# Running the ternary FFN of a batch inside the cross attention of the next

**Profile.** How to read it: one execution, slowest core, us unless ns; L and a number is a source line. 1 busy time by engine, 2 the same in 40 slices (tenths; PEclk the granted TensorE clock), 3 DMA queues, 4 the chain that set the end, 5 groups by cost and what they waited for, 6 DMA issues and landing times. The chain is left out here.

```text
span 1717.4 us, 21376 instructions
## 1 busy us (share of the span) xinstructions
PE 1306.9 (76%) x6122; PEld 714.4 (42%) x6126; DVE 1271.9 (74%) x2737; ACT 859.1 (50%) x1820; POOL 429.4 (25%) x279
## 2 busy tenths in 40 slices
PE   3777787877778876539997789998998999844432
PEld 1343344344434433439997322532352353241212
DVE  3999999999999997533333679349629817967996
ACT  3888898888988996101111224233314413317440
POOL 2201200310031000030001237126406606724451
PEclk8989989998998998669999889999999999965556
DMA  6667643663375230871111400000000000010001
GB/s 196 183 200 193 179 135 111 178 191 106 112 194 165 99 123 25 303 231 36 37 37 49 150 0 1 13 1 1 13 0 0 0 1 0 0 50 0 0 0 49
DMA packets 101333, 144.31 MB, mean 84 GB/s; under 512 B 8368, under 2 KB 63872, under 8 KB 100864
## 3 DMA queue, kind: packets, MB, share of 16 engines
q1 hardware_dynamic: 95808, 135.49, 26.0%
q0 software_dynamic: 1984, 4.72, 0.9%
q10 hardware_dynamic: 3456, 3.15, 0.5%
HBM read 107.41 MB, written 10.75 MB: 69 GB/s over the span
## 5 line engine op out<-in xcount | busy, mean ns | idle before, releaser
L454 ACT ACTIVATE a_prob<-a_prob,a_neg_max 128x512 f32<-128x512 f32 x512 | 366.7, 718 | 57.3 <-DVE a_neg_max L558 50.1
L558 DVE CUSTOM_DVE_ANT_0 a_prob<-a_bank,a_mask 128x512 f32<-128x512 f32 x512 | 336.0, 675 | 5.4 <-PE a_bank L350 5.4
L350 PE MATMUL a_bank<-a_k_packed,a_q_packed 96*128 96x512 bf16 x512 | 193.2, 411 | 132.7 <-DVE a_neg_max L558 118.2
L1307 ACT ACTIVATE c_prob<-c_prob 128x1024 f32<-128x1024 f32 x128 | 135.3, 1057 | 221.9 <-DVE c_prob L1417 220.8
L576 DVE SCALAR_TENSOR_TENSOR a_attn<-a_prob,a_coef 128x512 f32<-128x512 f32 x256 | 202.3, 790 | 5.4 <-PE a_bank L350 2.7
L359 PE MATMUL a_bank<-ident,a_attn 128*128 128x128 f32 x1024 | 169.8, 291 | 8.6 <-ACT a_attnT L462 8.6
L359 PEld LDWEIGHTS a_bank<-ident,a_attn 128*128 128x128 f32 x1024 | 129.4, 149 | 94.2 <-ACT a_attnT L462 41.8
L1417 DVE TENSOR_SCALAR c_prob<-c_scores 128x1024 f32<-128x1024 f32 x128 | 150.7, 1187 | 20.6 <-PE c_scores L1221 18.0
L1221 PE MATMUL c_scores<-c_qT,c_kT 64*128 64x512 f32 x512 | 141.0, 659 | 24.5 <-DVE c_prob L1417 20.4
L280 POOL TENSOR_TENSOR a_part<-a_rest,a_v 128x512 bf16<-128x512 f32 x32 | 45.5, 1422 | 437.5 <-DVE a_rest L521 437.5
L350 PEld LDWEIGHTS a_bank<-a_k_packed,a_q_packed 96*128 96x128 bf16 x512 | 51.2, 100 | 247.2 <-DVE a_neg_max L558 219.1
(11 more groups left out here) (251 smaller groups left out, 1994.9 us busy)
## 6 DMA issues: line engine op xcount, KB each, us to landing
a_mask<-in_mask_Bx16xSxS_ff_dram SPq DMA_DIRECT2D x64, 1024.0 KB, 5.4
b_w_all<-in_L_ffn_W_dram SPq DMA_DIRECT2D x16, 1024.0 KB, 14.0
a_k_packed<-a_part SPq DMA_DIRECT2D x96, 128.0 KB, 4.4
a_q_packed<-a_part SPq DMA_DIRECT2D x96, 128.0 KB, 5.3
x_sorted<-zeros SPq DMA_DIRECT2D x26, 128.0 KB, 5.6
b_x_slots<-x_sorted SPq DMA_DIRECT2D x26, 128.0 KB, 2.0
b_y_sorted<-b_y_slots ACTq DMA_DIRECT2D x24, 128.0 KB, 1.7
a_oT<-in_ctx_dram SPq DMA_DIRECT2D x4, 512.0 KB, 4.2
```

Of the source, the lines that this page charges most:

```text
L350: pe.matmul(score_ps[n % 4][:, :], q_packed[:, hm, q * P:(q + 1) * P], k_packed[:, hm, :], start=True, stop=True).then_inc(S["scores"], 1)
L454: act.activation(tile, tile, ACT.Exp, bias=neg_max[:, h % 2, q, m:m + 1], scale=-1.0, accum_out=row_sum[:, h % 2, m, q:q + 1]).then_inc(S[ ...
L558: dve.tensor_tensor_reduce(prob[:, h % 2, q, m, :], score_ps[(u * MAPS + m) % 4][:, :], mask[:, h % 2, q, :], -1.0, 3.0e38, ALU.add, ALU.m ...
L1307: act.activation(tile, tile, ACT.Exp).then_inc(S["exp"], 1)
```

**Starting point.**

- time, median of 3 runs (lowest to highest): 1721.62 us (1716.38 to 1723.93)
- profiled execution: its time, its span: 1719.18 us, 1717.4 us
- busy over the span: PE, DVE, ACT, POOL: 76%, 74%, 50%, 25%
- mean granted TensorE clock: 0.886

**Task.**

```python
def _L1_xattn_ref(latents, context, ...):     # 16 heads of 64
    lat = layernorm(latents, ln_l_w, ln_l_b); ctx = layernorm(context, ln_c_w, ln_c_b)
    q = (lat @ Wq)...; k, v = split(ctx @ Wkv)...
    attn = softmax(clip(q k^T * 64**-0.5, -11.0, 11.0))
    return (attn @ v) @ Wo + bo

def _L1_ffn_ref(x, w1, conv_w, conv_b, w2):   # 1024 hidden
    h = bit_linear(x, w1)                     # act_quant(x): 127 / max|x| per token; weights -1, 0, 1
    h = depthwise_conv1d(h, conv_w, conv_b)   # 3 taps along the tokens of one batch
    return bit_linear(silu(h), w2)

x = x + _L0_xattn_ref(_layernorm(x), ctx_1024, ctx_1024, mask, ...)
x = x + _L0_ffn_ref(_layernorm(x), ...)
x = x + _L1_xattn_ref(_layernorm(x), ctx_1024, ...)
x = x + _L1_ffn_ref(_layernorm(x), ...)
```

**Patch.** Cross attention and FFN become one function. While batch b is in its attention, the FFN of batch b-1 is done by the same engines, its instructions set between those of the attention; after the last batch the FFN of batch 3 runs by itself. The FFN has one PSUM bank for all that PE gives it, and rings of two buffers. In the attention, the sums of four pairs are gathered in one PSUM bank, 16 partitions for a head; one reciprocal of a quarter serves four pairs, and DMAs through a buffer in HBM spread the result. ACT copies the values out of PSUM and DVE scales them in SBUF. The weights are made in batch 0, the v jobs join those done ahead, the output bias goes to POOL, and the second normalisation of the latents is worked out from the moments of the first. Each batch is stored when it is done.

```diff
-        sum_ps = ctx.enter_context(nc.psum_tensor("c_sums", [P, 2, 512], F32))
+        sum_ps = ctx.enter_context(nc.psum_tensor("c_sums", [P, 512], F32))
+        bank = ctx.enter_context(nc.psum_tensor("d_bank", [P, 512], F32))
...
# TensorE
+                    for m in range(2):
+                        mm = pe.matmul(sum_ps[m * HD:(m + 1) * HD, :], pair_ones[:, g % HALF_PAIRS, :], key_sum[:, g % 2, m, :],
+                                       start=g % HALF_PAIRS == 0, stop=g % HALF_PAIRS == HALF_PAIRS - 1)
...
+                def wide(b, f):
+                    pe.wait_ge(S["bank_read"], use(b, H + f))
+                    for k in range(DK):
+                        mm = pe.matmul(bank[:, :], w1T[:, k, f * P:(f + 1) * P], xqT[:, k, :], start=k == 0, stop=k == DK - 1)
...
+                    for j in LATE:
+                        job(b, first, j)
+                        if not first and j in XQ_AFTER:
+                            turn_xq(b, XQ_AFTER[j])
+                    if not first:
+                        turn_spread(b, "undo_spread", UNDO)
...
+                            if p < PAIRS and k == 0 and not first:
+                                wide(b, p)
...
+                        for j in EARLY:
                             job(b + 1, False, j)
...
+                        project_out(b)
+                    if not first:
+                        down(b, 0)
+                        down(b, 1)
# SyncE
+                    sp.dma_start(recip_d, recip[0::16, :]).then_inc(S["recip_out"], 16)
+                    sp.wait_ge(S["recip_out"], (b * 2 + half + 1) * 16)
+                    for m in range(2):
+                        sp.dma_start(recip_b[m * HD:(m + 1) * HD, :, :], recip_d[...].broadcast_to([HD, HALF_PAIRS, SEQ]))...
# GpSimd, after the key sums of each pair p
+                        if not first:
+                            add_side(b, p)
# VectorE
+                def body(b, first, last):
+                    for j in LATE:
+                        if not first and j in PREPARE_BEFORE:
+                            prepare(b, PREPARE_BEFORE[j])
...
+                        copy_job(b, j)
+                    for p in range(PAIRS):
+                        for k in range(TOK_TILES):
+                            clip(b, p, k)
+                            if k == 0 and not first:
+                                scale_wide(b, p)
+                            if k == 2 and p and not first:
+                                last_tap(b, p - 1)
+                            if p == HALF_PAIRS + 1:
+                                invert(b, first, 0, k)
+                            if p == PAIRS - 1:
+                                normalise(b, k)
+                        if p == 2 and not last:
+                            ready_ctx(b + 1)
+                    if not first:
+                        last_tap(b, HID_TILES - 1)
+                        top_half(b, 0)
+                    for k in range(TOK_TILES):
+                        invert(b, first, 1, k)
+                    if first:
+                        weights_ternary()
+                    else:
+                        top_half(b, 1)
+                        top_both(b)
+                    for g in range(HALF_PAIRS, PAIRS):
+                        normalise(b, g)
+                    if not first:
+                        token_scales(b)
+                    if not last:
+                        ready_lat(b + 1)
+                    if not first:
+                        quantise(b)
+                    add_out(b)
+                    if not first:
+                        add_ffn(b)
```

More of the change, by code:

```diff
@@ new lines, in cross_attention_and_ffn @@
+        tok = sb("tok", [P, 4, TOK_TILES])
+        tok2 = sb("tok2", [P, 4, TOK_TILES])
+        spread = sb("spread", [P, TOK_TILES, P])
+        undo = sb("undo", [P, SEQ])
+        xqT = sb("xqT", [P, DK, SEQ], BF16)
+        h_pad = sb("h_pad", [P, 2, SEQ + 2])
+        side = sb("side", [P, 2, SEQ])
+        act_h = sb("act_h", [P, HID_TILES, SEQ])
+        top = sb("top", [P, 2, SEQ])
+        z = flat(side[:, :, :]).rearrange("p (q d) -> p q d", d=DIM)
+        up = top[:, 1, :]
+        w_raw = flat(act_h[:, :, :]).rearrange("p (i n) -> p i n", i=2)
@@ L1110, in cross_attention, with use, turned_weight @@
         ACT_JOBS, DVE_JOBS, N_JOBS = copied("a", len(JOBS)), copied("d", len(JOBS)), len(JOBS)
+        EARLY = range(len(EARLY_JOBS))
+        LATE = range(len(EARLY_JOBS), N_JOBS)
         STEPS = PAIRS * TOK_TILES
-        NORMED = PAIRS + 2
+        WEIGHT_USES = 9
+        XQ, UNDO, H, TOP, UP, Y, USES = 0, 2, 3, 11, 12, 13, 15
+        def use(b, i):
+            return b * USES + (WEIGHT_USES - USES + i)
+        def turned_weight(n):
+            i, n = 1 - n // 4, n % 4
+            return (i, n // 2, n % 2)
+        XQ_AFTER = {JOB_AT["q", 4]: 0, JOB_AT["q", 6]: 1}
+        TOP_AFTER, UP_AFTER = JOB_AT["k", 7], JOB_AT["v", 4]
+        TOTAL_AFTER = JOB_AT["ctx", 1]
+        WEIGHT_AFTER = {JOB_AT["v", f]: f for f in range(8)}
         def one(b):
@@ L1151, in _ @@
                 own = Steps(pool, S["pool_own"])
-                pool.memset(ones[:, :], 1.0).then_inc(S["ones_ready"], 1)
+                pool.memset(pair_ones[:, :, :], 0.0)
+                pool.memset(ones[:, :], 1.0)
+                own.done(pool.memset(h_pad[:, :, :], 0.0))
+                own.wait()
+                for j in range(HALF_PAIRS):
+                    s = pool.memset(pair_ones[:, j, 16 * j:16 * (j + 1)], 1.0)
+                s.then_inc(S["ones_ready"], 1)
                 for t in range(ALL_TILES):
@@ L1232, in values, with key_sums @@
                     mm.then_inc(S["values"], 1)
-                for j in range(len(EARLY_JOBS)):
+                def key_sums(b, first, g):
+                    pe.wait_ge(S["summed"], b * PAIRS + g + 1)
+                    if g % HALF_PAIRS == 0 and not (first and g == 0):
+                        pe.wait_ge(S["recip_ready"], b * 2 + g // HALF_PAIRS)
+                    for m in range(2):
+                        mm = pe.matmul(sum_ps[m * HD:(m + 1) * HD, :], pair_ones[:, g % HALF_PAIRS, :], key_sum[:, g % 2, m, :],
+                                       start=g % HALF_PAIRS == 0, stop=g % HALF_PAIRS == HALF_PAIRS - 1)
+                    mm.then_inc(S["sums"], 1)
@@ new lines, in project_out @@
+                def project_out(b):
+                    pe.wait_ge(S["normed"], (b + 1) * PAIRS)
+                    for q in range(TOK_TILES):
+                        for k in range(PAIRS):
+                            mm = pe.matmul(value_ps[:, q // 2, (q % 2) * DIM:(q % 2 + 1) * DIM], oT[:, k, q * P:(q + 1) * P], wo[:, k, :],
+                                           start=k == 0, stop=k == PAIRS - 1)
+                        if q % 2:
+                            mm.then_inc(S["wo_mm"], 1)
@@ new lines, in weights_total, with turn_weight @@
+                def weights_total():
+                    pe.wait_ge(S["rows_ready"], 1)
+                    for j in range(4):
+                        pe.transpose(bank[:, j * HID_TILES:(j + 1) * HID_TILES], tap_rows[:, j, :], ident[0:HID_TILES, 0:HID_TILES])
+                    pe.wait_ge(S["w_summed"], 4)
+                    pe.matmul(bank[:, P:P + 4], ones[:, :], w_sum[:, :], start=True, stop=True).then_inc(S["bank_written"], 1)
+                def turn_weight(n):
+                    i, a, c = turned_weight(n)
+                    pe.wait_ge(S["tern_ready"], 1 if i else 2)
+                    pe.wait_ge(S["bank_read"], n + 1)
+                    for r in range(4):
+                        f = 4 * c + r
+                        src = w_raw[:, 1, a * HID + f * P:a * HID + (f + 1) * P] if i else w_raw[:, 0, f * DIM + a * P:f * DIM + (a + 1) * P]
+                        mm = pe.transpose(bank[:, r * P:(r + 1) * P], src, ident[:, :])
+                    mm.then_inc(S["bank_written"], 1)
@@ new lines, in turn_xq, with turn_spread @@
+                def turn_xq(b, k):
+                    pe.wait_ge(S["xq_ready"], b)
+                    pe.wait_ge(S["bank_read"], use(b, XQ + k))
+                    for q in range(TOK_TILES):
+                        mm = pe.transpose(bank[:, q * P:(q + 1) * P], z[:, q, k * P:(k + 1) * P], ident[:, :])
+                    mm.then_inc(S["bank_written"], 1)
+                def turn_spread(b, name, i):
+                    pe.wait_ge(S[name], b)
+                    pe.wait_ge(S["bank_read"], use(b, i))
+                    for q in range(TOK_TILES):
+                        mm = pe.transpose(bank[:, q * P:(q + 1) * P], spread[:, q, :], ident[:, :])
+                    mm.then_inc(S["bank_written"], 1)
@@ new lines, in wide, with turn_top @@
+                def wide(b, f):
+                    pe.wait_ge(S["bank_read"], use(b, H + f))
+                    for k in range(DK):
```

(190 more changed lines are left out.)

611 lines of the change are left out of this document (211 added, 400 removed).

**Effect.** The kernel now needs 2.3% less time.

| | before | after |
|---|---|---|
| time, median | 1720.62 us | 1681.48 us |
| ratio, 95% interval | | 0.977 [0.975, 0.980] |
| profiled span | 1717.4 us | 1680.1 us |

The changed kernel is 39 us faster. Three readings answer to the rows of before. First the stretches (busy us of PE, PEld, DVE, ACT and POOL, then clock, DMA share, GB/s; PEld is TensorE's weight loads), to the earlier trace rows: the attention of batch 1 with the FFN of batch 0 in it, what follows up to the first clip of batch 2, and the last FFN alone.

A forecast was written before the change was run, and what follows sets the result against it. Before, DVE was taken to pace 83 us of an attention batch and PE to fill 58; with the change, PE and POOL decide the 83. 1717 - 122 + 32 + 9 + 40 - 13 = 1663; predicted 1662 us, range 1615 to 1710.

The forecast's parts named there:

- What the stage gives: FFN's own stage of 197 us shrinks to the last FFN alone at 75 us, giving 122 us.
- The prologue, with no second pass of statistics: Ahead of the attention's batches: the shorter prologue, without the second pass of statistics, gives 13 us back.
- A merged batch: Attention with hidden FFN: 83 us stretch stays near 83, the 58 us stretch grows 16 us in each of two batches, 32.
- the term put at nothing: Attention's 83 us stretch: DVE loses 22 us of reciprocals, takes about as much FFN work, so it stays near 83 us.
- the one put at 16: The 58 us stretch that PE fills: about 9 us of PE work and some 7 us of waits on DVE's token scales.
- TensorE's added work: PE's transposes and second product in the 58 us stretch: a quarter of 70 us at half the clock, about 9 us.
- The inversions: In the 83 us stretch DVE loses 24 of 32 reciprocals, 22 us, and takes about as much FFN work.
- The last batch: No next batch's jobs to hide the top, inversion, DMA spread and quantising behind: about 40 us more.
- The weights in batch 0: Batch 0 pays about 9 us for the weights on PE.
- The feared other side: One-bank chain does not fit a pair, POOL falls behind: 24 pairs take 12.5 not 9 us, ending at 1747; slower 0.08.

**Why the prediction held in its total and missed in several steps.**

The main cause of the 39 us: the four FFNs had a stage of 197.3 us to themselves, in which TensorE was busy 70 of 189 us, and three of them are now done within batches that TensorE nearly fills. Their stage shrinks to one FFN of 71.5 us, which gives 125.8 us. Hiding the three costs about 80 us of it, measured by leaving them out of the batches: that kernel takes 1597.0 us as a whole against 1681.5, and its four batches 79.7 us less. The prologue, which is all that stands ahead of VectorE's first clip of scores in the attention, is 7.6 us longer, and the attention's new form costs 1.3, so the profiled span falls by 37.3.

The forecast of 1662 us came nearer to the measured 1681.5 than its terms would let expect. Against a sum of 1663 the profiled span of 1680.1 is 17 us longer: 31 us of misses to the slow side (20.6 in the prologue, 10.6 in the two merged batches) stand against 14 to the fast side (5.6 in the last batch, 5.0 in batch 0, 3.8 in the FFN's stage). That they cancel by half is luck.

- What the stage gives. Said: 122 us, with the last FFN alone at 75. Measured: 125.8 us, 71.5 alone. Right within 4 us.
- The prologue, with no second pass of statistics. Said: 13 us less. Measured: 7.6 us more, of which 3.6 came in from the unchanged functions ahead (their last sum began at 937.7 instead of 934.1 us). This step failed by most. It took VectorE's pass, 970.6 to 983.5 us in the kernel before, for time of the path, but TensorE ran its jobs that make v beside it, 969.5 to 985.4, and the pass held them up by 1.7 us only. And while VectorE's list was counted, ScalarE's was not: the change puts the eight copies of v ahead of the root that VectorE waits for, and it waits 15.0 us. With the roots moved ahead of these copies the kernel takes 1671.8 us, 9.7 less. Even then the prologue is shorter by 5 us and not 13 (67.8 instead of 72.7 us from the last sum of the experts to the first clip): the latents are ready at 974.4 us, and TensorE ends its v jobs at 983.9. Some 3 of the 5 us come from the output bias, whose addition no longer stands ahead of the first clip.
- A merged batch. Said: the attention's stretch stays near 83 us, and the 58 us behind it get 16 more. Measured: 20.6 and 22.0 us more in batches 1 and 2. The 83 and 58 were cut 3.4 us behind the event at which TensorE turns to the next batch, its first transposes. Cut at this event in both kernels, the attention of batch 1 goes from 79.0 to 89.2 us and the rest from 61.8 to 72.1: the term put at nothing is 10.2 us, and the one put at 16 is 10.4. TensorE's added work was put at 9 us a batch, and it is 10.0 counted at full clock, with half of the busy time at the lower clock taken off. What the sum had not is the clock and the waiting: TensorE has its lower clock for 17.0 us of batch 1 instead of 6.8, which costs about 5.1 us more, and it is idle 16.9 us instead of 11.5. Why the clock falls more often in a merged batch no run here shows.
- Where the waiting is. From the first clip to the last a merged batch takes 83.7 us, and 69.7 with the FFN left out. TensorE waits 8.5 us for clips there, against 4.2. VectorE's convolution tap stands ahead of a clip and takes 1.82 us on average in a merged batch, 0.75 in the last FFN. No engine alone sets this stretch: the tap cut to one column gives 3 to 5 us of the 14, GpSimd's side addition cut to one column 2 to 3, and TensorE's product done twice adds 2.5 where the clock is the same. How the rest of the waiting divides was not settled.
- The inversions. Said: VectorE's 22 us of freed reciprocals make room for the FFN. With the 24 reciprocals put back into each batch the kernel takes 1698.2 us, 16.8 more. So the claim holds, but VectorE had some room besides. That VectorE sets the pace of the attention's 83 us did not hold alone: without any FFN in the batches the new attention, with these reciprocals gone, wins only 4 us of 140.7, and TensorE is then busy 127.4 of 136.6 us.
- The last batch. Said: 40 us more. Measured: 34.4, of which 9.4 stay when the FFN is left out of it. The weights in batch 0, said 9: that batch is 4.0 us longer, and making the weights costs about 3.1, by the kernel with the FFNs left out (139.7 us for batch 0 and 136.6 for batch 1). Both costs were put too high.
- The feared other side, 12.5 us a pair because GpSimd falls behind, did not come in its size: a merged batch has 8 pairs in 83.7 us from first to last clip, 10.5 a pair, against 9.1 before, and GpSimd is busy 65.0 of the 83.7 us.

**What to carry to other kernels.**

When a stage that leaves an engine idle is merged into one that another engine fills, the gain is the stage's time less what the merged stage grows by, and here that left 30% of it. It grows by the full engine's added work, by the clock at which that engine then runs, and by its waits. Before counting a shorter prologue as won, ask whether the work that goes ran beside a longer list of another engine, and follow each engine's own list to the instruction that the next engine waits for: an instruction moved ahead on an idle engine can delay a tiny one that everything hangs on. And an operation that is cheap alone has to be priced as it runs beside the engine it shares with.

**What the runs showed of the hardware.**

VectorE's convolution tap, with two inputs in SBUF, waits while GpSimd adds from SBUF: the tap of 128x512 takes 0.75 us in the last FFN, where no key sum runs, and up to 2.82 beside key sums. The same tap of 128x1 takes 0.22 us and still up to 2.29. The clips, which read PSUM, keep 1.15 to 1.23 throughout. Nor does every operation within SBUF wait: the 96 reciprocals of 128x128 that one run put back read one input from SBUF, and took 0.89 to 0.94 us, beside key sums or not. The Trainium skill, in "SBUF — State Buffer", section "Who interferes with whom", says that the two engines share a pair of ports that one instruction holds to its end, and that a VectorE instruction with two SBUF inputs contends with a GpSimd instruction that reads SBUF. The trace agrees: the one-column tap ends at 1167.10 us, the key sum at 1167.08.
